# GpSimd copies the own tokens side by side for the queries' projection; conversions, fills and warm-up matmuls move in a fused attention and feed-forward layer

## The diff under test

GpSimd copies the own tokens of `xT_hi` and of `xT_lo` into `own_hi` and `own_lo` (128x1024 each, in the memory of `aT_hi` and `aT_lo`, which are written much later). The queries' projection reads these with 256 adjacent columns, but for the first pass of the first group, which still reads every second column: 44 of the 48 query matmuls. The high parts of chunks 4 and 5 go from ScalarE to VectorE, as do the fills of the last two groups' rows in `k_st` (until now GpSimd's). Two of the subtractions inside a projection come one pass earlier; those of the last group go between the scores of the first heads, and the five `keep_warm` matmuls there go. The 8 of head 4 go too, and of the 10 before the last quad 6 remain. On GpSimd the low parts 11 and 12 go behind the last selection, that of chunk 13 (until now VectorE's) behind the second normalisation's powers, and the addition of the bias from head 19 to head 14.

```diff
-BY_POOL = [n for n in range(len(CHUNKS)) if n in (3, 6, 7) or FIRST_FFN <= n < LATE - 1 or n >= LATE and n % 2 == 1]
+BY_POOL = [n for n in range(len(CHUNKS)) if n in (3, 6, 7) or FIRST_FFN <= n < LATE or n >= LATE and n % 2 == 1]
...
-LOW_BY_POOL = {8: (8,), 12: (9,), 16: (10,), 23: (11,), 27: (12,)}
-BIAS_AT = 19
+LOW_BY_POOL = {8: (8,), 12: (9,), 16: (10,), H - 1: (11, 12)}
+BIAS_AT = 14
...
+        own_hi, own_lo = aT_hi, aT_lo
...
@@ gpsimd
+            for x, own, made in ((xT_hi, own_hi, t_hi), (xT_lo, own_lo, t_lo)):
+                pool.wait_ge(made, KT)
+                pool.tensor_copy(own[:, :, :], x.rearrange("p k (s o) -> p k s o", o=2)[:, :, :, 1]).then_inc(own_made, 1)
             low(3)
-            pool.wait_ge(rows_in, 32)
-            pool.wait_ge(w_lo_pool, 1)
-            for g in (2, 3):
-                fill_keys(pool, g, k_filled_pool)
-                pool.wait_ge(k_filled_pool, g - 1)
             low(6)
...
             reciprocal_deviation(QT, TT)
-            for n in range(LATE, len(CHUNKS)):
+            for n in range(LATE - 1, len(CHUNKS)):
                 if n in BY_POOL:
                     low(n)
@@ scalar
             parts(1)
-            high(4)
             parts(2)
-            high(5)
             parts(3)
...
-            act.wait_ge(k_filled_pool, 2)
@@ vector
-            low(4)
-            low(5)
+            for n in (4, 5):
+                high(n)
+                low(n)
+            fill_keys(dve, 2, k_filled)
+            fill_keys(dve, 3, k_filled)
...
-                    if (c, i) == (7, 0):
-                        low(LATE - 1)
@@ tensor, project
-                own = [x.rearrange("p k (s o) -> p k s o", o=2)[:, :, :, 1] for x in (xT_hi, xT_lo)]
+                among = xT_hi.rearrange("p k (s o) -> p k s o", o=2)[:, :, :, 1]
...
-                    last = pe.matmul((keys, queries)[c], w[:, 1 - c, k, :], ((xT_hi, xT_lo), own)[c][x][:, k],
+                    tokens = among if g == 0 and c == 1 and part == 0 else ((xT_hi, xT_lo), (own_hi, own_lo))[c][x]
+                    last = pe.matmul((keys, queries)[c], w[:, 1 - c, k, :], tokens[:, k],
                                      start=(part == 0 and k == 0), stop=(part == 2 and k == KT - 1))
...
                     for part in (1, 2):
+                        pe.wait_ge(own_made, part)
                         for k in range(KT):
                             matmul(1, part, k)
...
-                        if c == 0:
-                            subtract(g - 1, *((1, 0), (0, 1), (1, 1))[part])
+                        if c == 0 and part == 0:
+                            subtract(g - 1, 1, 0)
+                            subtract(g - 1, 0, 1)
+                        if c == 0 and part == 1:
+                            subtract(g - 1, 1, 1)
@@ tensor, shifted_scores
-                if h == 4:
-                    keep_warm(8, bank[0])
@@ tensor, main list
-            keep_warm(3)
-            subtract(G - 1, 1, 0)
-            keep_warm(2)
-            subtract(G - 1, 0, 1)
             scores(0, 1)
             for h in range(4 * AHEAD):
                 scores(h, 0)
                 scores(h + 1, 1)
+                values(h // AHEAD, h % AHEAD * 4, h % AHEAD * 4 + 4)
                 if h == 0:
+                    subtract(G - 1, 1, 0)
+                    subtract(G - 1, 0, 1)
+                if h == 1:
                     subtract(G - 1, 1, 1)
-                values(h // AHEAD, h % AHEAD * 4, h % AHEAD * 4 + 4)
...
-            keep_warm(10)
+            keep_warm(6)
             weigh_values(QUADS - 1, (0, 1, 2, 3))
```

More of the change, by code:

```diff
@@ L180, in kernel_body @@
         k_filled = sem("k_filled")
-        k_filled_pool = sem("k_filled_pool")
         small_in = sem("small_in")
@@ L194, in kernel_body @@
         t_lo = sem("t_lo")
+        own_made = sem("own_made")
         w_hi_done = sem("w_hi_done")
@@ L709, in product, with keep_warm @@
                 return ins
-            def keep_warm(n, out=bank[2]):
+            def keep_warm(n):
                 for _ in range(n):
-                    pe.matmul(out, warm[:, 0:P], warm[:, :], start=True, stop=True)
+                    pe.matmul(bank[2], warm[:, 0:P], warm[:, :], start=True, stop=True)
             def subtract(g, c, i):
@@ L788, in scores @@
                     pe.wait_ge(slopes_in, 16)
-                if t == 1 and h in (0, HG):
+                if t == 1 and h % HG == 0:
                     pe.wait_ge(k_filled, h // HG + 1)
-                if t == 1 and h in (2 * HG, 3 * HG):
-                    pe.wait_ge(k_filled_pool, h // HG - 1)
                 if t == 1 and h % HG == 0:
```

## The computation

```python
def layer(x):
    x = x + attention(layernorm(x))
    return x + ffn(layernorm(x))

def attention(x):
    qkv = x @ w_attn + b_attn
    q, k, v = split into (B, S, 32, 16)
    scores = einsum('bqhd,bkhd->bhqk', q, k) / 16
    scores = where(causal, scores + slopes * (key_pos - query_pos), -inf)
    return einsum('bhqk,bkhd->bqhd', softmax(scores), v).reshape(B, S, 512) @ w_proj + b_proj

def ffn(x):
    return (silu(x @ w_gate.T) * (x @ w_up.T)) @ w_down.T
```

## Where the time went without the edit

| | |
|---|---|
| time, median of 3 runs | 167.23 us (166.88 to 167.71) |
| the profiled execution's own time | 166.2 us |
| its span, slowest core | 164.3 us |
| busy: PE / PEld / DVE / ACT / POOL | 152.0 / 111.3 / 102.4 / 79.5 / 69.3 us |
| share of the chain that ended last: PE / DVE / ACT / POOL / DMA | 71% / 10% / 5% / 4% / 4% |

### Its profile

How to read it: one execution, slowest core, us unless ns; L and a number is a source line. 1 busy time by engine, 2 the same in 40 slices (tenths; PEclk the granted TensorE clock), 3 DMA queues, 4 the chain that set the end, 5 groups by cost and what they waited for, 6 DMA issues and landing times.

```text
span 164.3 us, 2955 instructions; the slowest of 8 cores (163.0 to 164.3 us)
## 1 busy us (share of the span) xinstructions
PE 152.0 (93%) x1088; PEld 111.3 (68%) x1088; DVE 102.4 (62%) x246; ACT 79.5 (48%) x128; POOL 69.3 (42%) x103
## 2 busy tenths in 40 slices
PE   6769999999999879989899999998999999999991
PEld 2257776875766445555556564847989999999980
DVE  0679940205999997999699957566754273532231
ACT  3049475777107355867376553116844646511110
POOL 1371019950005542589869995020723235500000
PEclk9987999999999999999999999999999999999999
DMA  4999738999999997031340125200356334000003
GB/s 143 213 290 290 274 102 149 330 334 239 295 243 260 236 250 249 3 102 41 126 128 1 31 101 171 89 0 0 91 190 223 140 115 141 4 0 0 0 0 128
DMA packets 10761, 23.49 MB, mean 143 GB/s; under 512 B 1958, under 2 KB 5687, under 8 KB 10359
## 3 DMA queue, kind: packets, MB, share of 16 engines
q1 hardware_dynamic: 8972, 21.88, 45.5%
q10 hardware_dynamic: 1552, 1.15, 2.4%
q0 software_dynamic: 224, 0.30, 0.6%
HBM read 20.43 MB, written 2.88 MB: 142 GB/s over the span
## 4 chain that ended last, share of the span: by engine, by line
PE 71%; DVE 10%; ACT 5%; POOL 4%; DMA 4%; issue 3%; SPq 1%; DVEq 0%; ACTq 0%
PE bank L708 23%; PE st_ps L732 8%; PE st_ps L708 7%; PE st_ps L781 6%; PE bank L732 5%; PE bank L804 5%; DVE bank L594 5%; DMA pt<-x 4%; PE st_ps L714 4%; PE bank L849 3%; PE st_ps L834 3%; POOL pt L411 2%; PE st_ps L929 2%; POOL x L431 2%; ACT w_hi L443 1%
## 5 line engine op out<-in xcount | busy, mean ns | idle before, releaser
L308 POOL TENSOR_TENSOR w_lo<-w_raw,w_hi 128x1024 fp32r<-128x1024 f32 x13 | 31.8, 2453 | 45.8 <-ACT w_hi L443 45.8
L594 DVE CUSTOM_DVE_ANT_0 bank<-bank,mask_qk_sb 128x512 f32<-128x512 f32 x64 | 34.2, 578 | 4.3 <-PE bank L804 3.4
L479 ACT ACTIVATE pt<-st_ps 128x640 f32<-128x640 f32 x32 | 22.4, 706 | 16.1 <-PE st_ps L834 15.6
L308 DVE TENSOR_TENSOR w_lo<-w_raw,w_hi 128x1024 fp32r<-128x1024 f32 x12 | 15.7, 1319 | 16.1 <-ACT w_hi L443 16.1
L411 POOL TENSOR_SCALAR_AFFINE_SELECT pt<-pt 128x128 f32<-128x128 f32 x64 | 19.6, 337 | 11.5 <-ACT pt L479 11.3
L443 ACT CAST w_hi<-w_raw 128x1024 fp32r<-128x1024 f32 x22 | 23.0, 1046 | 0.4
L804 PE MATMUL bank<-k_st,q_st 97*128 97x512 bf16 x64 | 16.9, 331 | 1.9 <-DVE mx L594 1.2
L708 PE MATMUL st_ps<-xT,w_hi 128*128 128x256 f32 x96 | 18.2, 284 | 0.0
L714 PE MATMUL st_ps<-warm 128*128 128x512 bf16 x58 | 15.1, 406 | 1.6 <-DVE warm L633 1.3
L708 PEld LDWEIGHTS st_ps<-xT,w_hi 128*128 128x128 f32 x96 | 15.3, 191 | 0.3
L708 PE MATMUL bank<-w_hi,xT 128*128 128x512 f32 x44 | 15.3, 396 | 0.1
(11 more groups left out here) (110 smaller groups left out, 264.8 us busy)
## 6 DMA issues: line engine op xcount, KB each, us to landing
w_raw<-weights SPq DMA_DIRECT2D x25, 512.0 KB, 4.6
k_st<-stack_k SPq DMA_DIRECT2D x4, 384.0 KB, 6.6
pt<-x SPq DMA_DIRECT2D x4, 256.0 KB, 4.9
k_st<-stack_k SPq DMA_DIRECT2D x4, 256.0 KB, 6.4
q_st<-stack_q SPq DMA_DIRECT2D x4, 192.0 KB, 5.2
stack_k<-k_part ACTq DMA_DIRECT2D x4, 128.0 KB, 3.5
k_st<-stack_k SPq DMA_DIRECT2D x4, 128.0 KB, 5.2
stack_k<-x ACTq DMA_DIRECT2D x4, 128.0 KB, 7.3
```

Source lines behind the costliest of these rows:

```text
L308: eng.tensor_tensor(w_lo[:, n % SLOTS, :], w_raw[:, n % RAW, :], w_hi[:, n % SLOTS, :].bitcast(F32), ALU.subtract).then_inc(done, 1)
L479: act.activation(pt_h[h % PT_RING], st_ps[h % 2][:, 0:ST_W], ACT.Exp, scale=1.0 / HD).then_inc(exp_done, 1)
L594: dve.tensor_tensor_reduce(out, out, mask_qk[:, S - n:S], 1.0, NEG, ALU.add, ALU.max, mx[:, h % 4, t:t + 1]).then_inc(maxed, 1)
```

## Timing with the edit

Faster: a run takes 3.7% less time than it did.

The changed kernel took 161.19 us (median of 4 executions, 160.74 to 163.44) against 167.32 us of the kernel before (median of 4, 166.88 to 167.71): a ratio of 0.9625, 95% interval 0.9582 to 0.9668, so 3.8% less time. The comparison leaves the 163.44 us execution out, in which one half of the chip ran slower than the other. The profiled execution took 160.74 us, its slowest core 159.0 us, against 164.3 us before.

A forecast was written before the change was run, and what follows sets the result against it. TensorE was taken to bound the kernel from 13 to 39 us and in the feed-forward. Gains of 5.8 + 0.7 + 0.9 + 0.3 = 7.7 us, cut to 6.9 for DMA, gave 160.3 us, range 158.4 to 163.5.

The forecast's parts named there:

- The faster read: Query projection: 44 of 48 query matmuls on adjacent columns save 0.107 us each, 4.7 us, all on the path.
- should be done: Projection: GpSimd, free from 13 to 24 us, finishes its two copies when the first group's queries need them.
- The five warm-up matmuls behind the projection: Before the first scores: these matmuls held 1.08 us of the chain, which their removal gains.
- ScalarE loses two roundings, so its cuts keep pace: Projection: with two roundings fewer, ScalarE cuts parts fast enough for the first scores to come about 5.8 us earlier.
- the sum: Whole kernel: gains of 5.8 + 0.7 + 0.9 + 0.3 = 7.7 us, before some is taken off for DMA.
- The 0.8 us taken off for DMA: DMA queues, full from 25 to 61 us, carry the stacking that earlier scores wait for; 6.9 us of gain remain.
- The eight warm-up matmuls at head 4: Head 4: they held 1.73 us, but VectorE is nearly full there, so only 0.7 us counted as gain.
- The last warm-up matmuls: Before the last quad: ten held 2.33 us; four fewer give 0.9 us, as low parts 11 and 12 leave the selections.
- Clearing GpSimd's backlog: After the first scores: moving work out of GpSimd's way gives perhaps 0.3 us.
- The way to a slower kernel: Gaps near 55 us or last quad: TensorE at half clock and stacking no earlier, ending near 169 us; slower 0.03.

## Review

### Why the prediction was right, and where its terms were off

The main cause of the gain is the query matmuls' read. With the own tokens in every second column, a matmul of 256 columns took 0.227 us; side by side it takes 0.118 us. With that read alone undone in the changed kernel, the cores took 24.7 to 25.0 us from the first projection matmul to the first score matmul. The changed kernel takes 20.3 us on its undisturbed cores and 21.5 us on the median core, so the read is worth 4.4 us where nothing else holds TensorE, and 3.2 us on the median core. In the time, undoing it gave 165.12 us (0.9866 of the kernel before, measured beside it) where the changed kernel has 161.19 us (0.9625): about 4 us, with 2.4 us of uncertainty either way, of the 6.1 us gained.

- The time: 160.3 us was forecast, with a range of 158.4 to 163.5; 161.19 us was measured.
- The faster read: 44 matmuls x 0.107 = 4.7 us forecast, 4.4 measured on undisturbed cores. Most of the rest is what TensorE waited for GpSimd's second copy: 0.2 to 0.3 us on most cores, 0.8 us on two, where it also began later. It took 2.0 to 2.1 us, the first one 1.15. That the copies "should be done" in time was nearly, not quite, right.
- The five warm-up matmuls behind the projection: 1.08 us forecast. The changed kernel without the faster read gained 1.2 us there.
- "ScalarE loses two roundings, so its cuts keep pace" was the step that failed, in two ways.
  - First, the roundings weren't what counted for the cuts. With the copies alone added to the kernel before, only 1.7 us came of the 4.4, as each group took 5.74 us over ScalarE's list instead of 4.96. Three kernels with a third pair of buffers for the cut parts of the last group take this apart. As it stands, such a kernel needs 20.5 us (median core) from the first projection matmul to the first score. With the subtractions one pass later again it needs 21.4 us, and only the group behind a remaining rounding slips. With the two roundings back on ScalarE and the subtractions early it needs 20.4 us, so the projection lost nothing, but VectorE began the maxima 22.7 to 23.5 us after the first projection matmul instead of 20.8 to 21.4, and the kernel took 163.7 us. So either relief frees the projection, and the moved roundings are needed for VectorE's start.
  - Second, ScalarE met a wait that the sum didn't have. The last group's parts go into the buffer of the second, whose store landed 6.3 us after its issue in full DMA queues. On six of eight cores this held TensorE for 0.6 to 1.8 us; with a third pair of buffers all cores took 20.3 to 20.9 us. That these buffers shorten the kernel's time is not shown: it took 161.02 us.
- The 0.8 us taken off for DMA was partly luck. It was meant for the stacking, for which TensorE did not wait in the changed kernel; the loss came from the store, the late copy, on one core a late load of weights, and the clock. From the sum of 7.7 us, 1.6 us are missing in the time.
- The eight warm-up matmuls at head 4: 0.7 us forecast, 1.2 us measured by putting them back. VectorE was less of a bound there than its 12.95 of 14.3 us busy suggested.
- The last warm-up matmuls, six left of ten: 0.9 us forecast, 2.33 - 1.47 = 0.86 us in the chain of waits.
- Clearing GpSimd's backlog: a gain of 0.3 us forecast, a loss seen. From the first score matmul to the first feed-forward matmul 1.4 us were gained at full clock, where the two terms above make 2.1. Two places hold the missing 0.7 us. Some 0.2 us is only moved: two subtractions of the last group, which stood before the first scores, now stand behind them (16.65 us instead of 16.47 to the first transposed scores). The other is one wait for VectorE, 0.94 us instead of 0.36, where a tiny rounding on VectorE now runs beside GpSimd's selections (shown in the last section). That the overlap causes it is read from the traces; no run separates it.
- The way to a slower kernel, half the clock near 55 us, did come on two of eight cores and cost them about 1.5 to 2 us. The eight removed matmuls at head 4 weren't the reason: with them put back the clock fell on four cores, before they were reached. But long falls are likelier in the changed kernel than in the one before, also by the record of all executions (last section), so the risk that the prediction named was real, by a cause that is open.

The two undisturbed cores spanned 155.9 us, 7.2 to 7.5 us less than before. That is close to the full sum of 7.7, partly by luck: 6.8 to 7.0 us of it lie in the two stretches, where one term gave more and another less than forecast, and the rest is an earlier start of the projection. The slowest core sets the time, and in the profiled execution it met three of the new troubles at once: the late copy (0.6 us more than on the undisturbed cores), the wait for the store (1.0 us) and the fallen clock (1.5 us).

### What to carry to other kernels

Look at the stride of what TensorE streams, not only at the count of columns: here 44 reads of every second fp32 column hid 4.4 us behind a TensorE that looked busy throughout. When the bounding engine gets faster by a fifth, lay the next engine's list beside the new beat (here 4.96 us a group against cut, subtract, cut, rounding, cut) and look for the double buffer that comes round sooner than its store lands. With several cores, read each stage on each core: the median core shows what a term is worth, the slowest what is paid.

### What the runs showed of the hardware

VectorE and GpSimd slowed each other. The timeline of both on one core of the changed kernel:

```profile
13.63 1.15 POOL L422 CAST aT_hi<-xT 128x1024 fp32r<-128x1024 f32 x1 [1.55 <-ACT xT L500]
...
15.22 3.25 DVE L310 TENSOR_TENSOR w_lo<-w_raw,w_hi 128x1024 fp32r<-128x1024 f32 x2
15.36 2.03 POOL L422 CAST aT_lo<-xT 128x1024 fp32r<-128x1024 f32 x1 [0.58 <-DVE xT L636]
...
22.33 2.98 POOL L310 TENSOR_TENSOR w_lo<-w_raw,w_hi 128x1024 fp32r<-128x1024 f32 x1 [4.94 <-ACT w_hi L443]
...
23.10 2.77 DVE L578 CAST w_hi<-w_raw 128x1024 fp32r<-128x1024 f32 x1
...
27.04 0.69 DVE L578 CAST w_hi<-w_raw 128x1024 fp32r<-128x1024 f32 x1
```

A copy of the same size took GpSimd 1.15 us, and 2.03 us beside VectorE's subtractions, two of which then took 3.25 us; in the kernel before, with GpSimd idle, the same two took 2.36 us. VectorE's rounding took 2.77 us beside GpSimd's subtraction and 0.69 us without it. The Trainium skill's page "GPSIMD Engine Reference", section "1. Specifications", names contention over the shared SBUF interfaces with VectorE instructions that have two SBUF inputs or run in a 2-port mode; this trace agrees that the two engines slow each other.

Even a tiny instruction can pay for it. The same place in the loop over the quads, on one core with the full clock, first in the kernel before, then in the changed one:

```profile
83.08 0.17 DVE L601 TENSOR_SCALAR mparts<-mx 128x8 bf16<-128x8 f32 x1
83.23 0.54 POOL L411 TENSOR_SCALAR_AFFINE_SELECT pt<-pt 128x128 f32<-128x128 f32 x2 [0.87 <-ACT pt L479]
...
84.03 0.64 PE L849 MATMUL bank<-pt,v_all 128*32 128x256 f32 x8 [0.36 <-DVE pv_lo L613]
```

```profile
75.84 1.52 POOL L413 TENSOR_SCALAR_AFFINE_SELECT pt<-pt 128x128 f32<-128x128 f32 x6
...
76.54 0.85 DVE L598 TENSOR_SCALAR mparts<-mx 128x8 bf16<-128x8 f32 x1
...
78.07 0.64 PE L848 MATMUL bank<-pt,v_all 128*32 128x256 f32 x8 [0.94 <-DVE pv_lo L610]
```

VectorE's rounding of 128x8 elements took 0.17 us on all eight cores of the kernel before, where GpSimd stood idle. It took 0.85 to 0.86 us on the six cores of the changed kernel with the full clock, where GpSimd is in a row of selections. TensorE's wait behind it grew from 0.36 to 0.94 us.

TensorE's clock fell to half near 55 us on some of the eight cores in every profiled execution: on one core in the kernel before, on two to five in the others. On a few cores it also fell near 12, 37 or 78 us. Other executions have only the mean granted clock of each core. It was 0.985 or less on 5 of 112 cores in 14 executions of the kernel before and on 1 of 32 with the copies alone, but on 7 of 32 of the changed kernel, on 5 of 32 with the eight warm-up matmuls put back, and on 10 of 40 with the read of every second column put back. So the changed kernel makes long falls likelier, and neither the faster read nor the eight removed matmuls is the reason. Which of its other parts is, stays open.
